# Rotary embedding of queries and keys: two products and a lane shuffle in place of four products

### Which function is being tuned?

```python
x = x + 0.5 * ffn(layernorm(x))          # 512 shared hidden units, 8 experts of which 2 are used
x = x + attn(layernorm(x))
x = x + 0.5 * ffn(layernorm(x))

def attn(x):
    q, k, v = split_heads(x @ qkv_w.T)   # 16 heads, D = 8
    q = q * cos + rotate_half(q) * sin   # rotate_half(t1, t2) = (-t2, t1), halves of 4 lanes
    k = k * cos + rotate_half(k) * sin
    w = softmax(q @ k.T / sqrt(D) + alibi)
    return (w @ v) @ proj_w.T + proj_b
```

### Which lines change?

Before, each side (queries, keys) was two products: with its weights, and with a copy of the weights whose lanes were rotated (`ROT_COL`, made in the preparation with the matrix `turn`). Now each side is one product. VectorE multiplies the PSUM bank twice, by the sines into `unswapped` and by the cosines into `turn_a`; a stream shuffle then moves the lanes of `unswapped` to their places in `turn_b`. The sign of the rotation lies in the table of sines. The rotated weights, their load, their two matmuls, their copy and their subtraction are gone from the preparation. The static table is written anew: a job A has 4 entries in `qk` (two halves of two products) where it had 8, other pieces are moved by some steps, some sums are taken after one step in place of two (`LAGS`), and filler matmuls (`WARM`) change. Unused functions are deleted.

```diff
 QKV_COL = 0
-ROT_COL = QKV_COL + 3 * DIM
-IN_COL = ROT_COL + 2 * DIM
+IN_COL = QKV_COL + 3 * DIM
...
+SWAPPED = [lane - lane % HD + (lane + HALF) % HD for lane in range(BLOCK)]
...
+    sin = sin * np.where(np.arange(P) % HD < HALF, 1.0, -1.0)[:, None]
     c["rope"] = np.stack([cos * SCALE, sin * SCALE, cos, sin], 1).astype(np.float32)
...
-                for i in range(2):
-                    nc.tensor.matmul(bank[7][:, i * P:(i + 1) * P], raw_qkv[:, i, :], turn[:, :], start=True, stop=True)
-                last = tr(bank[7][:, 2 * P:3 * P], raw_proj[:, :], ident[:, :])
-                last.then_inc(turned_in, 1)
+                tr(bank[7][:, 0:P], raw_proj[:, :], ident[:, :]).then_inc(turned_in, 1)
...
-WARM = {216: 3, 346: 1, 372: 1, 377: 2, 412: 1, 455: 1, 456: 1, 459: 7, 462: 8}
+WARM = {216: 3, 310: 2, 346: 1, 372: 1, 377: 2, 413: 1, 473: 1, 476: 1, 483: 7, 488: 8}
...
-            at["sums"] = [at["product"][1], at["product"][3]]
+            at["swap"] = [step + 1 for step in at["product"]]
+            at["sums"] = list(at["swap"])
...
-        norm2=(289, 291, 291), qk=(293, 293, 294, 294, 295, 295, 296, 296), value=(297, 297, 297, 297),
-        norms=(299, 300))),
+        norm2=(289, 291, 291), qk=(293, 293, 295, 295), value=(297, 297, 297, 297), norms=(299, 300))),
...
         def qk_bank(job, i):
-            return scores[:, 2] if job.wide and i % 2 else side_bank(job)
+            return scores[:, 2] if job.wide and i == 0 else side_bank(job)
...
-                    pe.wait_ge(turn_ready, 4 * of.chunk + which + 1)
+                    pe.wait_ge(turn_ready, 4 * of.chunk + 2 * which + 1)
...
-                elif i >= 2 or job.twin and i >= 1:
-                    pe.wait_ge(turn_ready, 4 * job.chunk + i - 1)
-                col = (QKV_COL, ROT_COL, QKV_COL + DIM, ROT_COL + DIM)[i]
-                last = times_weights(qk_bank(job, i), col, xn2_t, parts)
+                elif job.twin and i == 0:
+                    pe.wait_ge(turn_ready, 4)
+                last = times_weights(qk_bank(job, i), QKV_COL + DIM * i, xn2_t, parts)
...
-            def rotary_product(job, i):
-                side, rotated = divmod(i, 2)
+            def rotary_product(job, side):
                 at = slice(job.half * CHUNK, (job.half + 1) * CHUNK)
...
-                dst = (turn_a, turn_b)[rotated]
-                v.tensor_tensor(dst[:, :], qk_bank(job, i), rope[:, i, at], ALU.mult).then_inc(turn_ready, 1)
+                v.tensor_tensor(unswapped[:, :], qk_bank(job, side), rope[:, 2 * side + 1, at], ALU.mult)
+                v.tensor_tensor(turn_a[:, :], qk_bank(job, side), rope[:, 2 * side, at], ALU.mult).then_inc(turn_ready, 1)
+
+            def swapped_product(job, side):
+                at = slice(job.half * CHUNK, (job.half + 1) * CHUNK)
+                dve.wait_ge(turn_ready, 4 * job.chunk + 2 * side + 1)
+                v.stream_shuffle(turn_b[:, :], unswapped[:, :], SWAPPED).then_inc(turn_ready, 1)
```

More of the change, by code:

```diff
@@ L257, in program @@
             known = IN_COL + SHARED
-            UP, QKV, GATE, FOLD_IN, ROT, FOLD_OUT = range(1, 7)
+            UP, QKV, GATE, FOLD_IN, PROJ, FOLD_OUT = range(1, 7)
             fold_loads = [
@@ L327, in _ @@
                 act.wait_ge(turned_in, QKV)
-                copy(w_hi[:, QKV_COL:ROT_COL], bank[4][:, 0:3 * DIM]).then_inc(high_in, 1)
+                copy(w_hi[:, QKV_COL:IN_COL], bank[4][:, 0:3 * DIM]).then_inc(high_in, 1)
                 act.wait_ge(turned_in, GATE)
@@ L332, in _ @@
                 copy(w_hi[:, known:W_COLS], bank[5][:, :]).then_inc(high_in, 1)
-                act.wait_ge(turned_in, ROT)
-                copy(proj_t[:, :], bank[7][:, 2 * P:3 * P])
-                copy(w_hi[:, ROT_COL:IN_COL], bank[7][:, 0:2 * DIM]).then_inc(high_in, 1)
+                act.wait_ge(turned_in, PROJ)
+                copy(proj_t[:, :], bank[7][:, 0:P]).then_inc(high_in, 1)
                 act.wait_ge(turned_in, FOLD_OUT)
@@ L414, in _ @@
                 dve.wait_ge(high_in, QKV)
-                v.tensor_tensor(w_lo[:, QKV_COL:ROT_COL], bank[4][:, 0:3 * DIM], w_hi[:, QKV_COL:ROT_COL], ALU.subtract)
+                v.tensor_tensor(w_lo[:, QKV_COL:IN_COL], bank[4][:, 0:3 * DIM], w_hi[:, QKV_COL:IN_COL], ALU.subtract)
                 dve.wait_ge(xt_high, 1)
@@ L423, in _ @@
                 dve.wait_ge(high_in, FOLD_IN)
[L424 to L427, removed]
+                v.tensor_tensor(w_lo[:, known:W_COLS], bank[5][:, :], w_hi[:, known:W_COLS], ALU.subtract).then_inc(w_ready, 1)
                 dve.wait_ge(t_loaded, 16 * len(table_loads))
@@ L586 @@
         14, 14, 14, 21, 21, 21, 21, 29, 29, 29, 29, 42, 42, 42, 42, 47, 47, 47, 47, 52, 52, 52, 52, 58, 58, 60,
[L587 to L592, removed]
+        60, 64, 64, 64, 64), residual=73, norm2=(76, 87, 116), qk=(126, 126, 141, 141), value=(134, 134, 134,
+        134), norms=(157, 175), own=dict(rectify=(8, 11, 15, 20, 26, 33, 44, 48), square=(8, 18, 22, 26, 29, 34,
+        44, 49), scale=(46, 49, 54, 60), exp_logits=6, take_coef=37, moments2=82, power2=85, take_xt2=121,
+        take_low2=123, take_v=137, product=(138, 151), swap=(139, 154), sums=(149, 161), high=(154, 156),
+        low=(168, 173), square_qk=(154, 174), largest=(166, 188), statistics=-9, moments=-9, power=-9,
+        take_xt=-9, take_low=-9, first=190, minus=193, cast=203, bias=203))),
     ("A", 1, dict(front=(-1, 0, 0), norm=(2, 28, 32), gate=(38, 38, 38, 38), route=(46, 52, 60, 68, 78),
@@ L644 @@
-    ("C", 1, dict(front=(283, 303, 306), norm=(311, 331, 339), gate=(341, 341, 341, 341), route=(341, 342, 345,
+        qk=(164, 164, 177, 177), value=(184, 184, 186, 186), norms=(190, 217), own=dict(rectify=(56, 68, 72, 83,
+        88, 88, 105, 105), square=(65, 73, 80, 87, 98, 105, 105, 111), scale=(99, 104, 109, 123), exp_logits=42,
+        take_coef=90, moments2=137, power2=142, take_xt2=154, take_low2=162, take_v=189, product=(173, 181),
+        swap=(173, 188), sums=(179, 192), high=(183, 193), low=(188, 202), square_qk=(182, 203), largest=(198,
@@ new lines @@
+        218), statistics=3, moments=16, power=21, take_xt=35, take_low=37, bound=218, minus=218, fill=218))),
+    ("A", 2, dict(front=(-1, 0, 0), norm=(101, 118, 122), gate=(215, 218, 218, 218), route=(218, 222, 222, 222,
+        223), coef=223, hidden=(214, 214, 218, 218, 219, 219, 219, 219, 221, 221, 222, 222, 223, 223, 224, 224),
+        spread=(224, 226, 227, 228), outs=(219, 219, 219, 219, 219, 220, 221, 221, 221, 221, 222, 222, 225, 225,
+        226, 226, 226, 226, 227, 227, 229, 229, 229, 229, 229, 229, 229, 229, 229, 229, 230, 230), residual=231,
+        norm2=(231, 232, 236), qk=(237, 237, 239, 239), value=(241, 241, 241, 241), norms=(246, 247),
+        own=dict(xload=76, moments=106, power=112, take_xt=168, take_low=204))),
@@ new lines @@
+    ("A", 3, dict(front=(-2, -1, 0), norm=(216, 223, 225), gate=(230, 231, 231, 231), route=(232, 234, 234, 235,
+        237), coef=238, hidden=(232, 232, 233, 233, 234, 234, 235, 235, 236, 236, 242, 242, 243, 243, 246, 246),
+        spread=(241, 243, 244, 246), outs=(237, 237, 237, 237, 237, 237, 239, 239, 240, 240, 242, 242, 243, 244,
+        244, 244, 246, 246, 246, 246, 246, 246, 246, 247, 247, 247, 247, 247, 247, 248, 248, 248), residual=249,
+        norm2=(250, 252, 254), qk=(255, 255, 257, 257), value=(259, 259, 259, 259), norms=(261, 262),
+        own=dict(xload=134))),
@@ new lines @@
+    ("A", 4, dict(front=(0, 0, -1), norm=(233, 242, 249), gate=(250, 250, 250, 250), route=(251, 251, 256, 259,
+        259), coef=260, hidden=(250, 250, 251, 251, 252, 252, 253, 253, 254, 254, 260, 260, 263, 263, 264, 264),
+        spread=(262, 263, 264, 265), outs=(255, 255, 255, 258, 258, 258, 258, 258, 258, 258, 261, 261, 262, 262,
+        263, 265, 265, 265, 265, 265, 265, 265, 266, 266, 266, 267, 267, 267, 267, 267, 267, 267), residual=267,
+        norm2=(269, 271, 272), qk=(274, 274, 276, 276), value=(278, 278, 278, 278), norms=(280, 281))),
@@ new lines @@
+    ("A", 5, dict(front=(0, -1, 0), norm=(253, 259, 267), gate=(269, 269, 269, 269), route=(272, 274, 274, 276,
+        278), coef=279, hidden=(270, 270, 271, 271, 272, 272, 274, 274, 279, 279, 282, 282, 283, 283, 284, 284),
+        spread=(280, 282, 283, 284), outs=(274, 274, 274, 274, 274, 274, 277, 277, 277, 277, 279, 280, 280, 280,
+        281, 281, 283, 283, 285, 285, 285, 285, 286, 286, 286, 286, 286, 286, 286, 286, 287, 287), residual=287,
+        norm2=(289, 291, 291), qk=(293, 293, 295, 295), value=(297, 297, 297, 297), norms=(299, 300))),
@@ new lines @@
+    ("C", 0, dict(front=(257, 264, 268), norm=(277, 283, 288), gate=(290, 290, 290, 290), route=(292, 293, 293,
+        295, 295), coef=296, hidden=(289, 289, 291, 291, 292, 292, 298, 298, 301, 301, 302, 302, 303, 303, 304,
+        304), spread=(301, 302, 303, 305), outs=(292, 292, 292, 292, 292, 292, 299, 299, 300, 300, 300, 300,
```

(117 more changed lines are left out.)

108 lines of the change are left out of this document (20 added, 88 removed).

### What did one profiled run look like?

The page is one execution under the profiler, slowest core; times in us unless marked ns, Lnnn a source line. Parts: engine busy times, 40 slices in busy tenths (PEclk is TensorE's granted clock), DMA queues, the critical chain, the costliest instruction groups (busy, mean ns, idle before and its releaser), DMA issues.

```text
span 738.9 us, 14172 instructions
## 1 busy us (share of the span) xinstructions
PE 696.0 (94%) x5403; PEld 376.4 (51%) x5403; DVE 433.8 (59%) x1162; ACT 542.4 (73%) x471; POOL 205.5 (28%) x174
## 2 busy tenths in 40 slices
PE   6998899999999999999999999999998999998987
PEld 4785544454544444455545445454444344543576
DVE  3678635646767758647478583474554454535555
ACT  3776688777778678778787797777886888787614
POOL 1115323332242332343323223223122131230320
PEclk9999899998999999999999999999999999999999
DMA  8013522121354231204123102032422000010100
GB/s 266 1 30 92 173 53 69 29 90 40 92 134 103 67 91 33 70 26 117 42 63 93 50 20 87 7 101 60 106 48 59 8 5 5 24 51 20 37 16 19
DMA packets 41005, 46.07 MB, mean 62 GB/s; under 512 B 9186, under 2 KB 27210, under 8 KB 40802
## 3 DMA queue, kind: packets, MB, share of 16 engines
q1 hardware_dynamic: 39058, 43.70, 21.5%
q10 hardware_dynamic: 1872, 1.39, 0.6%
HBM read 25.48 MB, written 19.32 MB: 61 GB/s over the span
## 4 chain that ended last, share of the span: by engine, by line
PE 71%; ACT 15%; DVE 7%; issue 3%; POOL 1%; POOLq 0%; DVEq 0%; ACTq 0%
PE f_acc L1169 20%; PE f_bank_o L1322 14%; ACT weights L1565 14%; PE f_scores L1148 13%; PE f_bank_h L1119 12%; PE f_bank_c L1300 2%; PE f_acc L1322 1%; PE f_scores L1119 1%; PE f_bank_h L1360 1%; PE f_bank_h L1216 1%; PE f_bank_c L1258 1%; PE f_bank_c L1270 1%; PE f_bank_c L1260 1%; PE f_bank_h L1201 1%; DVE f_hid L1831 1%
## 5 line engine op out<-in xcount | busy, mean ns | idle before, releaser
L1565 ACT ACTIVATE weights<-f_scores 128x2048 f32<-128x2048 f32 (+6 forms) x220 | 400.3, 1819 | 107.8 <-PE f_scores L1148 104.2
L1169 PE MATMUL f_acc<-weights,v_res 128*9 128x512 f32 (+7 forms) x1920 | 233.2, 563 | 3.2 <-DVE f_o_out L1959 2.5
L1322 PEld LDWEIGHTS f_bank_o<-w_out,f_hid 128*128 128x128 f32 x928 | 118.6, 192 | 70.6 <-issue 62.8
L1322 PE MATMUL f_bank_o<-w_out,f_hid 128*128 128x128 f32 x928 | 134.8, 284 | 1.5 <-DVE f_hid L1831 1.0
L1148 PE MATMUL f_scores<-q_op,k_full 25*128 25x512 f32 (+10 forms) x1344 | 116.7, 390 | 16.8 <-ACT weights L1565 11.0
L1968 DVE TENSOR_TENSOR weights<-weights,ediag 128x512 f32<-128x512 f32 x128 | 95.2, 746 | 47.2 <-ACT weights L1565 44.4
L1604 POOL TENSOR_TENSOR f_hid<-f_hid,f_relu 128x512 f32<-128x512 f32 x52 | 75.7, 1458 | 151.9 <-DVE f_hid L1831 151.9
L1148 PEld LDWEIGHTS f_scores<-q_op,k_full 25*128 25x128 f32 (+1 forms) x1344 | 56.5, 184 | 79.8 <-ACT weights L1565 52.7
L1604 POOL TENSOR_TENSOR f_hid<-f_relu 128x512 f32<-128x512 f32 x52 | 58.6, 1126 | 135.5 <-ACT f_relu L1480 135.5
L1119 PE MATMUL f_bank_h<-xn_t,w_hi 128*128 128x512 f32 x224 | 82.8, 451 | 2.2 <-DVE xn_t L1720 2.2
L1480 ACT ACTIVATE f_relu<-f_bank_h 128x512 f32<-128x512 f32 x106 | 63.2, 597 | 19.4 <-PE f_bank_h L1119 19.1
(11 more groups left out here) (253 smaller groups left out, 739.4 us busy)
## 6 DMA issues: line engine op xcount, KB each, us to landing
q_parts<-f_parts SPq DMA_DIRECT2D x18, 256.0 KB
k_parts<-f_parts SPq DMA_DIRECT2D x18, 256.0 KB
q_op<-q_parts SPq DMA_DIRECT2D x48, 96.0 KB
k_full<-k_parts SPq DMA_DIRECT2D x48, 96.0 KB
o_scratch<-f_o_out SPq DMA_DIRECT2D x124, 18.0 KB
x_ln<-in_L_attn_x_dram SPq DMA_DIRECT2D x8, 256.0 KB, 3.2
rope<-const_rope SPq DMA_DIRECT2D x1, 2048.0 KB, 10.8
x_scratch<-f_res SPq DMA_DIRECT2D x8, 256.0 KB, 2.4
```

Source lines behind the costliest of these rows:

```text
L1169: last = nc.tensor.matmul(acc[BLOCK * j:BLOCK * j + VW, 0:cols], v_res[:, c // HALVES, kt, col:col + VW], weights[:, n % WEIGHTS, j, at:at ...
L1322: last = nc.tensor.matmul(made[:, t * P:(t + 1) * P], hid[:, m, t * P:(t + 1) * P], w_out[:, m, :], start=(m == 0 and t == (2 * side if jo ...
L1565: nc.scalar.activation(weights[:, n % WEIGHTS, :, cols], scores[:, :, cols], ACT.Exp).then_inc(exps_done, 1)
```

### How long did it take before?

| what | value |
|---|---|
| time, median of 3 runs | 738.4 us (737.02 to 742.9) |
| the profiled execution's own time, and its span | 740.8 us, 738.9 us |
| busy share of the span | PE 94%, PEld 51%, DVE 59%, ACT 73%, POOL 28% |
| chain that ended last, by engine | PE 71%, ACT 15%, DVE 7% |
| mean granted clock of TensorE | 0.986 |
| exponentials of one step (128 x 2048) | 220 on ACT, mean 1819 ns |
| weighted sums (L1169) | 1920 matmuls, 233.2 us busy |
| scores (L1148) | 1344 matmuls, 116.7 us busy |

### What was predicted before the run?

The prediction took TensorE to bound the kernel where the change acts. From 738.4 us it took 7 for dropped products, added 1.5 for head shuffles and took 0.5 for preparation: 732.4, predicted as 732.5 us, range 727 to 739.

### Faster or slower?

Run time went up by 0.96%.

The changed kernel took 746.83 us (median of 4 executions, 740.57 to 750.58) against 738.98 us: ratio 1.0096, 95% interval 1.0062 to 1.0130. Ten more executions, later, gave 747.03 us and 1.0112 (1.0074 to 1.0150). So it is slower by about 1%, some 8 us.

The account below looks back on a forecast made before the run.

Parts of the forecast that it names:

- TensorE bounds the kernel in the attention stage, and 60 to 70% of the 10.6 us of its dropped products come back: Attention stage: twelve dropped products of 0.88 us each free 10.6 us of TensorE, about 7 us of it shortening the path.
- one step of 2.48 us at that floor: Attention step from 136.10 to 138.58 us: already as short as its scores and exponentials allow, so it can't shrink.
- two steps of 3.0 us each that could shrink: Attention stage, 138.58 to 144.58 us: two steps above the floor of scores and exponentials, which can shrink.
- The new schedule, which was to move other products into the freed places: Attention stage: moving other products into freed places was part of counting about 7 us of gain.
- Four shuffles in the head cost 1.5 us, and TensorE's dropped products save little there: Head, 54 to 72 us: VectorE is nearly full; four shuffles add 2.8 us, 1.5 charged to the path.
- the 0.692 estimated: VectorE: each of sixteen shuffles estimated at 0.692 us, from a multiply of that size; 11 us in all.
- The preparation saves 0.5 us: Preparation: it loses a load, two matmuls and a copy, perhaps 0.5 us gained.
- Strongest way to the other side: VectorE delays the attention steps, 744 us: Attention: in-order VectorE delays diagonal multiplies and shared bank by half its added 11 us; slower by over 1%: 0.10.

Follow-up runs that it names:

- the first profile of the changed kernel: Changed kernel, nothing altered: profile of the fastest of its 14 executions, taken with the result; span 738.7 us beside 738.9 us before.
- the second: Changed kernel, nothing altered: another profile of the same kernel, showing the head in a typical execution; span 746.8 us.

### Why was the prediction wrong?

The forecast was 732.5 us, a gain; the kernel takes 747 us. **The main cause of the slowdown is TensorE's granted clock, at some 5 of the 8 us.** In the changed kernel TensorE stands idle in more places, and its clock is at half, 1.2 instead of 2.4 GHz, for longer. Over 14 executions of the changed kernel the mean granted clock is 0.975, over 48 of the kernel before 0.989. A mean of 0.975 is 2 x 0.025 x 745 = 37 us at half clock, one of 0.989 is 16 us: 21 us more. Where the same 498 matmuls of the attention stage ran once at full clock and once with 6.8 us at half, they took 65.23 and 68.17 us, 0.43 us for each us at half; in the head, which makes the queries, keys and values of the first two chunks, it was 0.26 us. So 21 us cost between 5 and 9 us, an estimate from these rows. With 51 filler matmuls put into the idle places of the changed kernel and nothing else, the mean clock of ten executions was 0.988 and their mean time 742.0 us, beside 747.2 us without the fillers and 739.3 us for the kernel before at the same mean clock.

The other 2.7 us aren't explained by the mean clock. Two places are longer at full clock. With fillers in it the head takes 57.04 us, before it took 55.18; with the shuffles left out of the changed kernel it takes 55.38 us, so this 1.9 us comes with the shuffles on VectorE. The attention steps from the 104th to the 200th exponentials take 258.03 us, before 255.60. In a third of them the new static table alone makes 1.3 us: with it they take 88.45 us, 88.46 if the shuffles are left out, and 87.12 with the table of before. The preparation and other steps give some of it back. How much is left in all stays open, as the five executions with all fillers and the highest clocks (0.992 to 0.997) average 736.9 us, and the kernel before at such clocks 737.1.

The Trainium skill ("TensorE: Matmul & The Clock Gate", Part 1) says that the gate on TensorE's clock follows how busy the engine has lately been, and in its section on a second failure mode that short idle times between groups of matmuls make the clock go to and fro. The traces agree in part: in a profile of the changed kernel that spans 746.8 us the clock fell at 397.6 us behind waits of 1.01 and 1.10 us, in steps that had held products before; in another, of 738.7 us, the same two waits stand and it didn't fall. The page adds that the gate's phase differs from run to run; that agrees with this, and with one program running at 0.967 to 0.985.

Point by point:

- *TensorE bounds the kernel in the attention stage, and 60 to 70% of the 10.6 us of its dropped products come back.* This step failed. TensorE was busy for 295.64 of 303 us, but a busy share is an average over steps with different limits. With the rotated products alone left out of the kernel before, a stretch with eight of them shortened from 241.76 to 240.53 us, 0.15 us each instead of 0.88, and the kernel by 0.3% (0.9971). Nine of the twelve had stood in steps of 2.49 to 2.79 us, and 2.49 us, the time of scores and exponentials, is as short as such a step got. All twelve steps together gave about 2.5 us, where 7 had been counted. It isn't that a product never costs: with each kept product of the attention stage issued twice, the changed kernel took 754.03 us, 7 us more. In the changed kernel TensorE's idle time in the attention stage rose from 22.6 to 34.2 us: the saving turned into waiting. The forecast named one step of 2.48 us at that floor, and two steps of 3.0 us each that could shrink (they took 2.76 and 3.24 us); the first kind, or one close to it, was the rule. The new schedule, which was to move other products into the freed places, made some steps longer, as told above.
- *Four shuffles in the head cost 1.5 us, and TensorE's dropped products save little there.* The size was near, and its consequence was missed. A shuffle takes 0.731 us, near the 0.692 estimated, and at full clock the head is 1.9 us longer. But TensorE then waits 2.81 us at once in the head, and in two profiles of the changed kernel its clock is at about half from 68 to 89 us (0.51 and 0.54); with the clock the head takes 59.47 us, 4.3 us more than before. With all shuffles left out the kernel took 743.19 us at a mean clock of 0.980, 3.8 us less, so the shuffles, with what the clock does behind them, are about half of the loss.
- *The preparation saves 0.5 us.* About right: in the profile of 746.8 us the head's first matmul starts at 19.73 us, before at 20.08.
- *Strongest way to the other side: VectorE delays the attention steps, 744 us.* The time came near, the reason didn't: waits of the weighted sums for diagonal multiplies are 0.7 us in all in the profile taken with the result.
- Nothing in the forecast counted the clock, although the profile before showed it below 1 (0.986). This is the term that was missing: taking work from an engine was counted as gain or nothing, never as a loss.

What stays open is which idle place makes the clock fall in a given execution. Fillers in the head alone left it at 0.980, in the attention steps alone at 0.978, both together at 0.988; the two seem to be needed together, but in four of ten executions with both the clock was still at 0.976 to 0.981. The dropped products alone don't bring the loss: left out of the kernel before, they left the mean clock at 0.986 beside 0.988, although the one profile of that run has the half clock in the head, too (0.51 from 70 to 91 us). The new static table isn't the main cause, as with the table of before the changed kernel took 750.85 us, at a mean clock of 0.970.

### What carries over to other kernels?

Before work taken from a busy engine is counted as gain, ask of each step that held it what ends that step; where it is another engine, the work leaves only a hole. Then ask what the replacement adds to another engine's chain. On TensorE, waits that come of both can cost more than the work did, by the granted clock, so read the clock of many executions beside the times, and compare stretches of equal clock before the rest is put down to it. And don't judge by one profile: here the profiled execution was the fastest of 14 and showed no loss at all.

### What did the runs show of the hardware?

- One program ran at mean clocks from 0.967 to 0.985, and from 743.28 to 753.58 us, in ten executions on one chip.
- The clock's first rise moved, too. In the first profile of the changed kernel two matmuls of the preparation took 1.12 us together and the head's first matmul started at 16.0 us; in the second the same two took 2.07 us and it started at 19.73 us. The clock column shows 1.00 from 0 to 20 us in both, so a mean granted clock leaves this rise out. This is why a profile with a clock of 0.980 could be as short as that of the kernel before.
- A stream shuffle of 128 x 512 f32 took 0.731 us, longer than the two multiplies from PSUM of that size before it (0.690 and 0.680).
